# Layer 0 keeps P and V in float32 for PV: the float16 halves of both are taken out

## The chip, the cores and the metric

The kernel runs on all 8 cores of one Trainium2 chip. Every core does the same program on its own share of the rows. The time is the device time of the slowest core in microseconds (us); the median of three runs before the change is 269.3 us (268.4 to 270.49). Five engines work on a core: TensorE (PE in the profile, its loads of stationary operands PEld), VectorE (DVE), ScalarE (ACT), GpSimd (POOL) and SyncE (SP). Each runs its own list of instructions in order and waits on semaphores for the others.

## The reference, cut to what matters

Two layers; each adds attention times the SiLU of a mixture of experts to x. The change is in the attention of layer 0: 16 heads of 8 columns, 512 tokens and one global token, a mask by blocks of 64.

```python
qkv = (xg @ qkv_w.T).reshape(B, N, 3, H, D)
attn = jnp.einsum('bhqd,bhkd->bhqk', q, k) * scale
attn = jnp.where(mask[None, None], attn, -jnp.inf)
attn = jax.nn.softmax(attn, axis=-1)
out = jnp.einsum('bhqk,bhkd->bhqd', attn, v)      # PV
...
gu = jnp.einsum('th,ehn->ten', flat, gate_up_proj) + gate_up_bias
act = (up + 1.0) * glu
down = jnp.einsum('tei,eih->teh', act, down_proj) + down_bias
```

## The kernel before, in words

Layer 0 (`layer0`) is one block in which each engine's program is written out by hand. Its loop runs over `slots`, one for each head n = 0 to 15. It is a pipeline: in slot n, PE makes the scores of head n + 1 (`tensor_scores`, three parts u = 0, 1, 2), the transposed scores of head n with the row maxima subtracted (`tensor_transposed`), and PV of head n - 2 (`tensor_weighted`). From slot 2 on (`LAG0` = 2) each slot also holds one of 16 units of the experts (half an expert): after parts 0 and 1 of the scores PE computes gate and up (`tensor_part`, three matmuls of 512 columns each), and in every second slot from 5 to 13 the down projection of one expert (`tensor_down`, eight float32 matmuls). After the loop PE has the last two units, PV of head 14, two down projections, PV of head 15, the last down projection, then the output projection.

In a slot DVE takes row maxima (`vector_maxima`, three waits on PE), makes gate (L633), the gated product (L659), the clamp of up (L654), the low half of a weight of layer 1 (L1708), in even slots the normalised output of two heads (`vector_normalise`), and in even slots sums an expert (L707). Slots 1, 3 and 5 end with spreads of keys, three on DVE (L386) and one on POOL (L391). ACT takes the exponentials (L522, three pieces per head), tanh, up and splits of weights; POOL multiplies the experts' hidden values (L667, `e_hid`) and makes low halves of weights (L608, `w_gul`).

PE starts the scores of the next head only when DVE has taken all three maxima of the head before, because they share two banks of PSUM; DVE takes them only when PE has made them.

P is float32 (`a_p`, written by ACT's exponential). For PV it was split: ACT copied it to float16 (`a_ph`, L529, 1284 columns), POOL subtracted that from P to get the low half (`a_pl`, L536, 1284 columns). V was split likewise; its high and low halves lay side by side with a column of ones between (17 columns). A head has 15 pairs of a tile of queries and a chunk of keys; each pair had two matmuls: high P times 17 columns, low P times 9. P is the stationary operand: 127 columns for the first tile of queries, 128 for three tiles, one for the last. The normalisation then multiplied the 17 columns by the reciprocal (`a_zu`) and added the two halves.

Of the kernel before, what the change touches and what calls it, by code (L numbers as in the profile page):

```python
# [13 lines left out]
P = 128  # L14
# [11 lines left out]
NT = S // P  # L26
# [257 lines left out]
def project0(nc, m, k, xh, xl, w, q4, kz, v0, bank, x_ready):  # L284
# [16 lines left out]
    s = m.sems("p0", "w_rest w_high w_low made signed used last_made last_signed "  # L301
                     "last_used lasts_ready v_made v_high v_done pool_spread dve_spread")

# [108 lines left out]
    def scalar_values(act):  # L412
        act.wait_ge(s["v_made"], 1)
        nc.scalar.activation(v0[:, :, 0:NT, 0:D0].rearrange("p h t d -> p t h d"),
                             vacc.rearrange("p (t h d) -> p t h d", t=NT, h=H), ACT.Copy
                             ).then_inc(s["v_high"], 1)

    def vector_values(dve):
        dve.wait_ge(s["v_high"], 1)
        nc.vector.tensor_tensor(v0[:, :, 0:NT, D0 + 1:].rearrange("p h t d -> p t h d"),  # L420
                                vacc.rearrange("p (t h d) -> p t h d", t=NT, h=H),
                                v0[:, :, 0:NT, 0:D0].rearrange("p h t d -> p t h d"),
                                ALU.subtract).then_inc(s["v_done"], 1)

    def tensor_keys_ready(pe, n):
# [4 lines left out]
        if n == 0:  # L430
# [5 lines left out]
            "vector_spread": vector_spread, "gpsimd_spread": gpsimd_spread,  # L436
            "scalar_values": scalar_values, "vector_values": vector_values,
            "tensor_keys_ready": tensor_keys_ready, "used": s["used"],
# [3 lines left out]
def attention0(nc, m, k, q4, kz, v0, z0, bank, proj):  # L442
# [16 lines left out]
    zu = m.sb("a0_zu", [P, 2, 2, 5, DV])  # L459
    s = m.sems("a0", "o_preset smax_ready max_taken st_ready exp_done hi_ready lo_ready pv_done "  # L460
                     "r_ready o_taken z_ready")

# [53 lines left out]
    def scalar_exp(act, n, u):  # L516
        g = 3 * n + u
        a, w = BASE[u], (PW - BASE[2] if u == 2 else WIDTH[u])
        act.wait_ge(s["st_ready"], g + 1)
        if u == 0 and n >= 2:  # L520
            act.wait_ge(s["lo_ready"], n - 1)
        nc.scalar.activation(p32[:, n % 2, a:a + w], st[:, g % 2, 0:w], ACT.Exp, scale=scale  # L522
                             ).then_inc(s["exp_done"], 1)

    def scalar_high(act, n):
        act.wait_ge(s["exp_done"], 3 * n + 3)
        if n >= 3:
            act.wait_ge(s["pv_done"], n - 2)
        nc.scalar.activation(ph[:, n % 3, :], p32[:, n % 2, :], ACT.Copy  # L529
                             ).then_inc(s["hi_ready"], 1)  # L530

    def gpsimd_low(pool, n):
        pool.wait_ge(s["hi_ready"], n + 1)
        if n >= 3:
            pool.wait_ge(s["pv_done"], n - 2)
        nc.gpsimd.tensor_tensor(pl[:, n % 3, :], p32[:, n % 2, :], ph[:, n % 3, :], ALU.subtract  # L536
                                ).then_inc(s["lo_ready"], 1)

    def tensor_weighted(pe, n):
        pe.wait_ge(s["lo_ready"], n + 1)  # L540
        if n == 0:
            pe.wait_ge(s["o_preset"], 1)
            pe.wait_ge(proj["v_done"], 2)
        if n % 2 == 0 and n >= 2:
            pe.wait_ge(s["o_taken"], n // 2)
        for qi, (q0, cnt) in enumerate(QT):
            ob = o[0:cnt, n % 2, qi, :]
            for ch in range(qi + 1):
                a = BASE[ch] + q0 - FIRST[ch]
                nc.tensor.matmul(ob, ph[:, n % 3, a:a + cnt], v0[:, n, ch, :],  # L550
                                 start=ch == 0, stop=False)
                ins = nc.tensor.matmul(ob[:, 0:D0 + 1], pl[:, n % 3, a:a + cnt],
                                       v0[:, n, ch, 0:D0 + 1], start=False, stop=ch == qi)
        ins.then_inc(s["pv_done"], 1)

    def vector_preset(dve):

        dve.wait_ge(proj["v_done"], 1)
        nc.vector.memset(o, 1.0).then_inc(s["o_preset"], 1)

    def vector_normalise(dve, j):
# [7 lines left out]
        dve.wait_ge(s["o_taken"], j + 1)  # L569
        parts = zu[:, b].rearrange("p h q d -> p q h d")  # L570
# [3 lines left out]
    return {"tensor_scores": tensor_scores, "vector_maxima": vector_maxima,  # L574
            "tensor_transposed": tensor_transposed, "scalar_exp": scalar_exp,
            "scalar_high": scalar_high, "gpsimd_low": gpsimd_low,
            "tensor_weighted": tensor_weighted, "vector_preset": vector_preset,
# [168 lines left out]
def layer0(nc, m, k, x, w, loaded, later, const_parts):  # L746
# [3 lines left out]
    with ExitStack() as ctx:  # L750
# [55 lines left out]
        def _(pe):  # L806
# [19 lines left out]
            for n in slots:  # L826
# [12 lines left out]
                if n == LAG0 + 1:  # L839
                    pe.wait_ge(proj["v_done"], 2)  # L840
                    route["tensor_turn"](pe)
# [18 lines left out]
        def _(dve):  # L860
# [21 lines left out]
            for n in slots:  # L882
# [3 lines left out]
                for u in range(3):  # L886
# [11 lines left out]
                    if u == 2 and 0 <= unit < UNITS0:  # L898
                        moe["vector_clamp"](dve, unit)
                if n == 0:  # L900
                    proj["vector_values"](dve)
                if n in spread_at:
# [28 lines left out]
        def _(act):  # L931
# [15 lines left out]
            for n in slots:  # L947
                unit = n - LAG0
                for u in range(3):
# [7 lines left out]
                if n < H:  # L957
                    att["scalar_high"](act, n)
                if n == LAG0 + 1:
# [13 lines left out]
        def _(pool):  # L973
# [14 lines left out]
            for n in slots:  # L988
# [7 lines left out]
                if unit % 2 == 0 and -2 <= unit < UNITS0 - 2:  # L996
                    moe["gpsimd_split"](pool, unit // 2 + 1)
                if n < H:
                    att["gpsimd_low"](pool, n)

# [823 lines left out]
```

## Time and profile before

| | |
|---|---|
| median of three runs | 269.3 us |
| the profiled execution, its own span | 267.2 us |
| PE busy | 220.2 us (82%) |
| DVE busy | 228.5 us (86%) |
| ACT busy | 157.3 us (59%) |
| POOL busy | 142.9 us (53%) |
| POOL L536 (low half of P), 16 times | 42.7 us |
| ACT L529 (high half of P), 16 times | 20.4 us |

Layer 0's loop runs from about 27 to 147 us of the span, its tail to 158 us; layer 1 follows and is not touched. A busy PE is one with a matmul in its pipeline; the start of one matmul and the start of the next tell better what each costs, as the ends overlap.

### The profile page before, as it was taken

Reading aid. Unit: us, or ns where it says so; the run is one execution under the profiler, and the core shown is the slowest. Engines: PE = TensorE matmul, PEld = TensorE weight load, DVE = VectorE, ACT = ScalarE, POOL = GpSimd, SP = SyncE. Lnnn points to the kernel's source line nnn. Section 1 sums busy time; section 2 is a strip of 40 time slices with the busy share of each in tenths; the row PEclk is TensorE's granted clock in tenths of the full one; section 3 lists DMA queues with packets and bytes.
Section 4 is the critical chain, followed back from the end, with each engine's and each line's share of the span. In section 5 each row is a group of like instructions: output and inputs, shape, how many; then the busy total and the mean of one; then the engine's idle time right before and its main releaser. Section 6 shows DMA issues by size and latency. Waiting matters only on the chain. (4 is left out here: it accounts for less than half of the span.)

```text
span 267.2 us, 5910 instructions; the slowest of 8 cores (257.1 to 267.2 us)
## 1 busy us (share of the span) xinstructions
PE 220.2 (82%) x2251; PEld 147.0 (55%) x2251; DVE 228.5 (86%) x482; ACT 157.3 (59%) x289; POOL 142.9 (53%) x131
## 2 busy tenths in 40 slices
PE   7399986949979696998698975785899889889882
PEld 2153544536747474666456943343577667667672
DVE  0647789997999999999999977899879999999744
ACT  2133685726666665657384010576489889889851
POOL 5325092847748383757567007016158677586870
PEclk9655997795979798699868899999599999999998
DMA  6930011010101101000389009000000000000000
GB/s 147 244 118 2 1 42 39 1 59 22 59 22 45 37 6 58 22 20 22 56 173 268 4 7 304 4 2 0 0 2 0 2 2 2 2 2 0 2 4 20
DMA packets 11595, 12.20 MB, mean 46 GB/s; under 512 B 616, under 2 KB 9624, under 8 KB 11440
## 3 DMA queue, kind: packets, MB, share of 16 engines
q1 hardware_dynamic: 11424, 11.55, 15.8%
q8 instruction: 18, 0.29, 0.4%
q10 hardware_dynamic: 144, 0.28, 0.4%
q14 instruction: 9, 0.07, 0.1%
HBM read 11.66 MB, written 0.17 MB: 44 GB/s over the span
## 5 line engine op out<-in xcount | busy, mean ns | idle before, releaser
L1138 POOL TENSOR_TENSOR a_pl<-a_p,a_ph 128x1024 f16<-128x1024 f32 (+1 forms) x16 | 33.1, 2067 | 25.4 <-ACT a_ph L1131 25.4
L536 POOL TENSOR_TENSOR a_pl<-a_p,a_ph 128x1284 f16<-128x1284 f32 x16 | 42.7, 2669 | 0.8 <-ACT a_ph L529 0.8
L522 ACT ACTIVATE a_p<-bank 128x512 f32<-128x512 f32 (+2 forms) x48 | 25.0, 522 | 22.0 <-PE bank L511 22.0
L473 PE MATMUL bank<-kz,q 128*128 128x192 f16 (+1 forms) x64 | 20.9, 375 | 18.0 <-DVE a_mx L488 18.0
L488 DVE TENSOR_REDUCE a_mx<-bank 128x1 f16<-128x192 f32 (+1 forms) x64 | 31.5, 531 | 3.8 <-PE bank L473 3.4
L667 POOL TENSOR_TENSOR e_hid<-e_th,e_up 128x512 f32<-128x512 f32 x14 | 17.8, 1271 | 25.0 <-issue 14.5
L1123 ACT ACTIVATE a_p<-bank 128x512 f32<-128x512 f32 x32 | 19.1, 597 | 12.6 <-PE bank L1111 11.8
L511 PEld LDWEIGHTS bank<-moved,a_mx 128*128 128x128 f16 x224 | 19.3, 109 | 8.2 <-issue 3.5
L659 DVE SCALAR_TENSOR_TENSOR e_th<-e_th,e_gate 128x512 f32<-128x512 f32 x16 | 23.8, 1490 | 0.0
L502 PE MATMUL bank<-q,kz 128*128 128x512 f16 (+4 forms) x80 | 23.3, 311 | 0.2 <-DVE a_mx L488 0.2
L511 PE MATMUL bank<-moved,a_mx 128*128 128x128 f16 (+1 forms) x224 | 22.9, 223 | 0.0
L649 ACT ACTIVATE e_th<-e_gate 128x512 f32<-128x512 f32 x16 | 10.0, 627 | 21.4 <-DVE e_gate L633 21.4
L608 POOL TENSOR_TENSOR w_gul<-w_gu,w_guh 128x512 f16<-128x512 f32 x8 | 9.3, 1157 | 24.8 <-ACT w_guh L604 24.8
L473 PEld LDWEIGHTS bank<-kz,q 128*128 128x128 f16 x64 | 6.1, 108 | 27.8 <-DVE a_mx L488 21.2
L529 ACT ACTIVATE a_ph<-a_p 128x1284 f16<-128x1284 f32 x16 | 20.4, 1273 | 0.5
L1080 DVE TENSOR_REDUCE a_mx<-bank 128x1 f16<-128x512 f32 x32 | 20.5, 683 | 0.1
L1070 PE MATMUL bank<-a_k,a_q 128*128 128x512 f16 x32 | 11.0, 398 | 9.2 <-DVE a_k L1061 8.5
L1208 POOL TENSOR_TENSOR e_wl<-w_e,e_wh 128x256 f16<-128x256 f32 x16 | 10.8, 673 | 14.1 <-ACT e_wh L1204 14.1
L693 PE MATMUL bank<-w_down,e_hid 128*128 128x128 f32 x128 | 17.8, 299 | 0.0
L550 PE MATMUL bank<-v,a_ph 128*128 128x17 f16 (+2 forms) x240 | 16.5, 174 | 1.1 <-DVE a_zu L567 1.1
L1110 PE MATMUL bank<-a_q,a_k 128*128 128x256 f16 x64 | 17.1, 282 | 0.1
L1131 ACT ACTIVATE a_ph<-a_p 128x1024 f16<-128x1024 f32 x16 | 16.9, 1056 | 0.4
(214 smaller groups left out, 733.3 us busy)
## 6 DMA issues: line engine op xcount, KB each, us to landing
han<-rb_scratch SPq DMA_DIRECT2D x3, 1024.0 KB, 14.1
w_gu<-in_gu SPq DMA_DIRECT2D x8, 256.0 KB, 3.6
w_late<-in_late SPq DMA_DIRECT2D x16, 128.0 KB, 2.2
w_e<-in_e SPq DMA_DIRECT2D x4, 512.0 KB, 7.3
w_down<-in_down SPq DMA_DIRECT2D x1, 1024.0 KB, 11.1
more<-in_more SPq DMA_DIRECT2D x1, 552.0 KB, 7.0
first<-in_first ACTq DMA_DIRECT2D x1, 269.5 KB, 5.2
x<-in_x SPq DMA_DIRECT2D x1, 256.0 KB, 6.4
```

The lines of the kernel that those rows point to most:

```text
L473: ins = nc.tensor.matmul(flat[:, at:at + w], q4[:, n // G, i * P:(i + 1) * P], kz[:, n, 0:w], start=True, stop=True)
L488: ins = nc.vector.reduce_max(mx[:, n % 2, i:i + 1], flat[:, tile_at[i]:tile_at[i] + SEEN[i]], AXX)
L502: nc.tensor.matmul(ob[:, col:col + WIDTH[ch]], kz[:, n, ch * P:(ch + 1) * P], q4[:, n // G, first - 1:S], start=True, stop=False)
L511: ins = nc.tensor.matmul(ob[:, at:at + w], mx[:, n % 2, i:i + 1].to_broadcast([P, P]), k["neg_id16"][:, P - w:P], start=False, stop=i == N ...
L522: nc.scalar.activation(p32[:, n % 2, a:a + w], st[:, g % 2, 0:w], ACT.Exp, scale=scale).then_inc(s["exp_done"], 1)
L529: nc.scalar.activation(ph[:, n % 3, :], p32[:, n % 2, :], ACT.Copy).then_inc(s["hi_ready"], 1)
L536: nc.gpsimd.tensor_tensor(pl[:, n % 3, :], p32[:, n % 2, :], ph[:, n % 3, :], ALU.subtract).then_inc(s["lo_ready"], 1)
L659: nc.vector.scalar_tensor_tensor(th[:, u % 3, :], th[:, u % 3, :], 1.0, gate[:, u % 3, :], ALU.add, ALU.mult).then_inc(s["glu_done"], 1)
L667: nc.gpsimd.tensor_tensor(hid[:, u % 4, :], th[:, u % 3, :], up[:, u % 3, :], ALU.mult).then_inc(s["hid_done"], 1)
L1080: nc.vector.reduce_max(mx[:, h % 2, i:i + 1], smax[:, i, :], AXX).then_inc(s["max_taken"], 1)
L1123: nc.scalar.activation(p32[:, h % 2, 2 * u:2 * u + 2, :], st[:, u, :].rearrange("p (c n) -> p c n", c=2), ACT.Exp).then_inc(s["exp_done"], 1)
L1138: nc.gpsimd.tensor_tensor(pl[:, h % 2, some], p32[:, h % 2, some], ph[:, h % 2, some], ALU.subtract).then_inc(s["lo_ready"], 1)
```

## The change

P stays float32 and is the stationary operand as it is; V is float32 with 8 columns and the column of ones (9). ACT's copy, POOL's subtraction, two subtractions on DVE that made V's low half, and the addition of the halves are gone. Each of the 15 pairs of a head has one float32 matmul with 9 moving columns. P has three buffers instead of two; the exponential now waits for PV of three heads before instead of for POOL, and PV waits for the exponential itself.

```diff
-        nc.vector.tensor_tensor(v0[0:1, :, NT, D0 + 1:], vlast.rearrange("p (h d) -> p h d", h=H),
-                                v0[0:1, :, NT, 0:D0], ALU.subtract).then_inc(s["v_done"], 1)
...
-    def vector_values(dve):
...
-    DV = 2 * D0 + 1
+    DV = D0 + 1
...
-    p32 = m.sb("a0_p32", [P, 2, PW])
-    ph = m.sb("a0_ph", [P, 3, PW], F16)
-    pl = m.sb("a0_pl", [P, 3, PW], F16)
+    p32 = m.sb("a0_p32", [P, 3, PW])
...
-        if u == 0 and n >= 2:
-            act.wait_ge(s["lo_ready"], n - 1)
+        if u == 0 and n >= 3:
+            act.wait_ge(s["pv_done"], n - 2)
...
-    def scalar_high(act, n):
...
-        nc.scalar.activation(ph[:, n % 3, :], p32[:, n % 2, :], ACT.Copy
-                             ).then_inc(s["hi_ready"], 1)
-
-    def gpsimd_low(pool, n):
...
-        nc.gpsimd.tensor_tensor(pl[:, n % 3, :], p32[:, n % 2, :], ph[:, n % 3, :], ALU.subtract
-                                ).then_inc(s["lo_ready"], 1)
...
-        pe.wait_ge(s["lo_ready"], n + 1)
+        pe.wait_ge(s["exp_done"], 3 * n + 3)
...
-                nc.tensor.matmul(ob, ph[:, n % 3, a:a + cnt], v0[:, n, ch, :],
-                                 start=ch == 0, stop=False)
-                ins = nc.tensor.matmul(ob[:, 0:D0 + 1], pl[:, n % 3, a:a + cnt],
-                                       v0[:, n, ch, 0:D0 + 1], start=False, stop=ch == qi)
+                ins = nc.tensor.matmul(ob, p32[:, n % 3, a:a + cnt], v0[:, n, ch, :],
+                                       start=ch == 0, stop=ch == qi)
...
-        nc.vector.tensor_tensor(zu[:, b], o, r[:, b].unsqueeze(3).to_broadcast(
-            [P, 2, 5, DV]), ALU.mult).then_inc(s["o_taken"], 1)
...
-        nc.vector.tensor_tensor(z0[:, :, 2 * j:2 * j + 2, :], parts[:, :, :, 0:D0],
-                                parts[:, :, :, D0 + 1:], ALU.add).then_inc(s["z_ready"], 1)
+        nc.vector.tensor_tensor(z0[:, :, 2 * j:2 * j + 2, :],
+                                o[:, :, :, 0:D0].rearrange("p h q d -> p q h d"),
+                                r[:, b].rearrange("p h q -> p q h").unsqueeze(3).to_broadcast(
+                                    [P, 5, 2, D0]), ALU.mult).then_inc(s["z_ready"], 1)
...
-        v0 = m.sb("v0", [P, H, 5, 2 * D0 + 1], F16)
+        v0 = m.sb("v0", [P, H, 5, D0 + 1])
```

On PE, in a slot that holds a down projection, this stood between the transposed scores (`a_mx`) and that projection before; `v` is V, and the two P halves alternate (the rows of the first and last pairs):

```order
L511 MATMUL bank<-moved,a_mx 128x1
L550 MATMUL bank<-v,a_ph 127x17
L552 MATMUL bank<-v,a_pl 127x9
L550 MATMUL bank<-v,a_ph 128x17
L552 MATMUL bank<-v,a_pl 128x9
...
L550 MATMUL bank<-v,a_ph 1x17
L552 MATMUL bank<-v,a_pl 1x9
L693 MATMUL bank<-w_down,e_hid 128x128 x8
```

The same place in the changed kernel (`a_p` is the float32 P):

```order
L498 MATMUL bank<-moved,a_mx 128x1
L524 MATMUL bank<-v,a_p 127x9
L524 MATMUL bank<-v,a_p 128x9 x9
L524 MATMUL bank<-v,a_p 1x9 x5
L662 MATMUL bank<-w_down,e_hid 128x128 x8
```

Thirty matmuls of a head have become 15, at the same place of PE's order; the rows around them have not moved.

On POOL, in the middle of the loop of slots, this stood before:

```order
L667 TENSOR_TENSOR e_hid<-e_th,e_up 128x512
L608 TENSOR_TENSOR w_gul<-w_gu,w_guh 128x512
L536 TENSOR_TENSOR a_pl<-a_p,a_ph 128x1284
L667 TENSOR_TENSOR e_hid<-e_th,e_up 128x512
L536 TENSOR_TENSOR a_pl<-a_p,a_ph 128x1284
```

And this stands there now:

```order
L636 TENSOR_TENSOR e_hid<-e_th,e_up 128x512 x2
L577 TENSOR_TENSOR w_gul<-w_gu,w_guh 128x512
L636 TENSOR_TENSOR e_hid<-e_th,e_up 128x512 x2
```

The subtraction is out of every slot; POOL goes from one product of the experts to the next, and to the low half of a weight in every second slot.

## Rows read from the trace of the kernel before

**Rows 1.** Windows: us; busy us of PE, PEld, DVE, ACT, POOL; clock; DMA share, GB/s

```profile
27.07:36.22 9.15, 8.69 (x70) 4.74 (x68) 6.91 (x13) 6.96 (x13) 2.26 (x2) 1.00 0.00 1
36.22:62.07 25.85, 18.36 (x198) 12.24 (x198) 25.41 (x52) 15.22 (x25) 15.57 (x9) 0.83 0.12 37
62.07:119.33 57.26, 50.24 (x562) 34.40 (x561) 54.46 (x90) 34.52 (x60) 36.58 (x21) 0.84 0.11 33
119.33:152.70 33.37, 28.89 (x317) 21.80 (x318) 32.67 (x57) 17.65 (x30) 18.39 (x11) 0.85 0.46 105
```

**Rows 2.** Timeline of DVE: start us, us, instruction, xcount

```profile
80.47 2.54 DVE L659 SCALAR_TENSOR_TENSOR e_th<-e_th,e_gate 128x512 f32<-128x512 f32 x1
84.63 2.85 DVE L654 TENSOR_SCALAR e_up<-e_up 128x512 f32<-128x512 f32 x1
```

**Rows 3.** Timeline of POOL

```profile
84.38 2.82 POOL L536 TENSOR_TENSOR a_pl<-a_p,a_ph 128x1284 f16<-128x1284 f32 x1
```

**Rows 4.** Single lines of DVE: xcount, shortest/median/longest ns, first and last start

```profile
L659 DVE SCALAR_TENSOR_TENSOR e_th<-e_th,e_gate x16: 674/681/2995, 48.2 to 148.4; 128x512 f32<-128x512 f32 x16
L654 DVE TENSOR_SCALAR e_up<-e_up x16: 410/416/2847, 44.7 to 148.1; 128x512 f32<-128x512 f32 x16
L386 DVE TENSOR_SCALAR kz<-p_k,first x12: 340/862/2733, 18.4 to 72.8; 128x512 f16<-128x512 f16 x12
```

**Rows 5.** Timeline of DVE between 36 and 62 us

```profile
37.97 4.01 DVE L386 TENSOR_SCALAR kz<-p_k,first 128x512 f16<-128x512 f16 x3
...
48.23 2.90 DVE L659 SCALAR_TENSOR_TENSOR e_th<-e_th,e_gate 128x512 f32<-128x512 f32 x1
...
53.93 3.23 DVE L386 TENSOR_SCALAR kz<-p_k,first 128x512 f16<-128x512 f16 x3
```

**Rows 6.** Timeline of PE: idle before, and whom it waited for, in brackets

```profile
81.96 0.20 PE L550 MATMUL bank<-v,a_ph 128*127 128x17 f16 x1
...
82.08 0.17 PE L550 MATMUL bank<-v,a_ph 128*128 128x17 f16 x1
82.10 0.17 PE L552 MATMUL bank<-v,a_pl 128*128 128x9 f16 x1
...
82.92 2.05 PE L693 MATMUL bank<-w_down,e_hid 128*128 128x128 f32 x16
84.81 0.38 PE L473 MATMUL bank<-kz,q 128*128 128x192 f16 x2
...
88.98 0.39 PE L473 MATMUL bank<-kz,q 128*128 128x512 f16 x1 [1.45 <-DVE a_mx L488]
...
89.67 0.20 PE L550 MATMUL bank<-v,a_ph 128*127 128x17 f16 x1
...
119.58 0.39 PE L473 MATMUL bank<-kz,q 128*128 128x192 f16 x2 [0.66 <-DVE a_mx L488]
...
122.16 0.39 PE L473 MATMUL bank<-kz,q 128*128 128x512 f16 x1
```

**Rows 7.** PE's loads, float32, moving 128 columns: timeline, and its group (mean ns)

```profile
154.13 0.97 PEld L794 LDWEIGHTS bank<-more,zts 128*128 128x128 f32 x8 [0.77 <-ACT zts L969]
...
L794 PEld LDWEIGHTS bank<-more,zts 128*128 128x128 f32 x8 | 1.0, 191 | 0.8 <-ACT zts L969 0.8
```

**Rows 8.** Windows, PE alone: us, busy (x), granted clock, DMA share, GB/s

```profile
92.00:94.00 2.00, 2.00 (x9) 0.50 0.21 66
...
120.00:122.00 2.00, 2.00 (x19) 1.00 0.20 66
```

**Rows 9.** Timeline of PE at the start of two slots that begin after a wait

```profile
77.09 0.55 PE L473 MATMUL bank<-kz,q 128*128 128x192 f16 x2 [0.75 <-DVE a_mx L488]
...
81.28 0.38 PE L473 MATMUL bank<-kz,q 128*128 128x512 f16 x1
...
91.37 0.61 PE L473 MATMUL bank<-kz,q 128*128 128x192 f16 x2 [0.65 <-DVE a_mx L488]
...
95.32 0.38 PE L473 MATMUL bank<-kz,q 128*128 128x512 f16 x1
```

More of the change, by code:

```diff
@@ L301, in project0 @@
     s = m.sems("p0", "w_rest w_high w_low made signed used last_made last_signed "
-                     "last_used lasts_ready v_made v_high v_done pool_spread dve_spread")
+                     "last_used lasts_ready v_made v_done pool_spread dve_spread")
     def copies(n):
@@ L415, in scalar_values @@
                              vacc.rearrange("p (t h d) -> p t h d", t=NT, h=H), ACT.Copy
-                             ).then_inc(s["v_high"], 1)
-    def vector_values(dve):
[L419 to L423, printed above, removed]
+                             ).then_inc(s["v_done"], 1)
     def tensor_keys_ready(pe, n):
@@ L436, in project0 @@
             "vector_spread": vector_spread, "gpsimd_spread": gpsimd_spread,
-            "scalar_values": scalar_values, "vector_values": vector_values,
+            "scalar_values": scalar_values, "last_signed": s["last_signed"],
             "tensor_keys_ready": tensor_keys_ready, "used": s["used"],
@@ L454, in attention0 @@
     mx = m.sb("a0_mx", [P, 2, NT], F16)
-    p32 = m.sb("a0_p32", [P, 2, PW])
-    ph = m.sb("a0_ph", [P, 3, PW], F16)
-    pl = m.sb("a0_pl", [P, 3, PW], F16)
+    p32 = m.sb("a0_p32", [P, 3, PW])
     r = m.sb("a0_r", [P, 2, 2, 5])
-    zu = m.sb("a0_zu", [P, 2, 2, 5, DV])
-    s = m.sems("a0", "o_preset smax_ready max_taken st_ready exp_done hi_ready lo_ready pv_done "
-                     "r_ready o_taken z_ready")
+    s = m.sems("a0", "o_preset smax_ready max_taken st_ready exp_done pv_done r_ready z_ready")
     def tensor_scores(pe, n, u):
@@ L519, in scalar_exp @@
         act.wait_ge(s["st_ready"], g + 1)
-        if u == 0 and n >= 2:
-            act.wait_ge(s["lo_ready"], n - 1)
-        nc.scalar.activation(p32[:, n % 2, a:a + w], st[:, g % 2, 0:w], ACT.Exp, scale=scale
+        if u == 0 and n >= 3:
+            act.wait_ge(s["pv_done"], n - 2)
+        nc.scalar.activation(p32[:, n % 3, a:a + w], st[:, g % 2, 0:w], ACT.Exp, scale=scale
                              ).then_inc(s["exp_done"], 1)
-    def scalar_high(act, n):
-        act.wait_ge(s["exp_done"], 3 * n + 3)
-        if n >= 3:
-            act.wait_ge(s["pv_done"], n - 2)
-        nc.scalar.activation(ph[:, n % 3, :], p32[:, n % 2, :], ACT.Copy
-                             ).then_inc(s["hi_ready"], 1)
-    def gpsimd_low(pool, n):
-        pool.wait_ge(s["hi_ready"], n + 1)
-        if n >= 3:
-            pool.wait_ge(s["pv_done"], n - 2)
-        nc.gpsimd.tensor_tensor(pl[:, n % 3, :], p32[:, n % 2, :], ph[:, n % 3, :], ALU.subtract
-                                ).then_inc(s["lo_ready"], 1)
     def tensor_weighted(pe, n):
-        pe.wait_ge(s["lo_ready"], n + 1)
+        pe.wait_ge(s["exp_done"], 3 * n + 3)
         if n == 0:
             pe.wait_ge(s["o_preset"], 1)
-            pe.wait_ge(proj["v_done"], 2)
+            pe.wait_ge(proj["v_done"], 1)
+            pe.wait_ge(proj["last_signed"], 1)
         if n % 2 == 0 and n >= 2:
-            pe.wait_ge(s["o_taken"], n // 2)
+            pe.wait_ge(s["z_ready"], n // 2)
         for qi, (q0, cnt) in enumerate(QT):
@@ L549, in tensor_weighted @@
                 a = BASE[ch] + q0 - FIRST[ch]
-                nc.tensor.matmul(ob, ph[:, n % 3, a:a + cnt], v0[:, n, ch, :],
-                                 start=ch == 0, stop=False)
-                ins = nc.tensor.matmul(ob[:, 0:D0 + 1], pl[:, n % 3, a:a + cnt],
-                                       v0[:, n, ch, 0:D0 + 1], start=False, stop=ch == qi)
+                ins = nc.tensor.matmul(ob, p32[:, n % 3, a:a + cnt], v0[:, n, ch, :],
+                                       start=ch == 0, stop=ch == qi)
         ins.then_inc(s["pv_done"], 1)
     def vector_preset(dve):
-        dve.wait_ge(proj["v_done"], 1)
+        dve.wait_ge(proj["last_signed"], 1)
         nc.vector.memset(o, 1.0).then_inc(s["o_preset"], 1)
@@ L566, in vector_normalise @@
         dve.wait_ge(s["r_ready"], j + 1)
-        nc.vector.tensor_tensor(zu[:, b], o, r[:, b].unsqueeze(3).to_broadcast(
-            [P, 2, 5, DV]), ALU.mult).then_inc(s["o_taken"], 1)
-        dve.wait_ge(s["o_taken"], j + 1)
-        parts = zu[:, b].rearrange("p h q d -> p q h d")
-        nc.vector.tensor_tensor(z0[:, :, 2 * j:2 * j + 2, :], parts[:, :, :, 0:D0],
-                                parts[:, :, :, D0 + 1:], ALU.add).then_inc(s["z_ready"], 1)
+        nc.vector.tensor_tensor(z0[:, :, 2 * j:2 * j + 2, :],
+                                o[:, :, :, 0:D0].rearrange("p h q d -> p q h d"),
+                                r[:, b].rearrange("p h q -> p q h").unsqueeze(3).to_broadcast(
+                                    [P, 5, 2, D0]), ALU.mult).then_inc(s["z_ready"], 1)
     return {"tensor_scores": tensor_scores, "vector_maxima": vector_maxima,
             "tensor_transposed": tensor_transposed, "scalar_exp": scalar_exp,
-            "scalar_high": scalar_high, "gpsimd_low": gpsimd_low,
             "tensor_weighted": tensor_weighted, "vector_preset": vector_preset,
@@ L839, in _ @@
                 if n == LAG0 + 1:
-                    pe.wait_ge(proj["v_done"], 2)
+                    pe.wait_ge(proj["v_done"], 1)
                     route["tensor_turn"](pe)
@@ L899, in _ @@
                         moe["vector_clamp"](dve, unit)
-                if n == 0:
-                    proj["vector_values"](dve)
                 if n in spread_at:
@@ L956, in _ @@
                         moe["scalar_up"](act, unit)
-                if n < H:
-                    att["scalar_high"](act, n)
                 if n == LAG0 + 1:
@@ L997, in _ @@
                     moe["gpsimd_split"](pool, unit // 2 + 1)
-                if n < H:
-                    att["gpsimd_low"](pool, n)
 def attention1(nc, m, k, xh, xl, w, han, z1, bank, v_done):
```

## Prediction, made before the changed kernel ran

> **What bounds the kernel now.** I read the stages of layer 0 first, then DVE's timeline, then PE's. In the three stages from slot 2 on DVE is busy for 25.41 of 25.85 us, 54.46 of 57.26 and 32.67 of 33.37 [rows 1]: these stages go at DVE's pace, and PE is the one that waits, for DVE's maxima: 1.45 us ahead of part 2 of one slot [rows 6], 0.65 us ahead of the next [rows 9].
>
> But DVE's busy time is not all work. The product L659 takes 0.68 us as a rule and the clamp L654 0.42 us [rows 4]; in the pair of slots from 78 to 92 us they took 2.54 and 2.85 us [rows 2]. The long clamp ends when POOL's low half of P ends: that ran from 84.38 to 87.20 us, the clamp from 84.63 to 87.48 [rows 2, 3]. So some operations of DVE stand still while POOL runs. A pair of slots loses (2.54 - 0.68) + (2.85 - 0.42) = 4.3 us of DVE to the low half; between 36 and 62 us three spreads of keys took 4.01 and again 3.23 us instead of 3 x 0.34, and a product 2.90 us [rows 4, 5].
>
> **What the change takes away.** POOL's subtraction leaves, and with it DVE's standing still: 4 x 4.3 = 17.2 us in slots 5 to 12, about 54.5 - 17 = 37 us of DVE left there; between 36 and 62 us it is 3.0 + 2.2 + 2.2 = 7.4 us. POOL's other operations stay (the products, the low halves of weights, the spreads) and will catch DVE at other places; I leave 2.4 us of the 7.4 to them, an estimate, as a spread on POOL stands beside each three on DVE. ACT loses 16 copies, DVE a few short operations. These cost and bring nothing by themselves in slots 5 to 12 if DVE no longer sets the pace. That hangs on PE.
>
> **What it puts on PE.** Now a head has 15 float32 matmuls. The eight of a down projection appear as 16 in the trace [rows 6], so a float32 matmul is two passes, and a head keeps 30 pairs of load and matmul. Before, PV of a head took from 81.96 to 82.92, 0.96 us: 10 of its pairs have one stationary column, and those with 128 float16 columns come 0.02 us apart (82.08, 82.10) [rows 6]. Not so where the stationary operand has 127 columns: two of these took 0.12 us (81.96 to 82.08), 0.06 each. For a float32 load of 128 columns I have two rows, both with 128 moving columns: eight loads in 0.97 us, the last of which takes 0.19, so (0.97 - 0.19) / 7 = 0.111 us apart [rows 7], and 16 passes from 82.92 to 84.81, 0.118 us apart [rows 6]. Moving only 9 columns could make them closer, if the moving side sets this spacing. Bounds: 0.06 us below (the 127-column load), 0.118 above. I take 0.111, because the load itself, at 191 ns [rows 7], shows the length; PV moves too few columns to be the limit. The ten with one column keep the 0.02 to 0.03 of before. So PV of a head takes 20 x 0.111 + 10 x 0.025 + 0.08 for its ends = 2.55 us, 1.59 us more than before; at 0.06 it would be 1.55.
>
> **The sum, stage by stage, against the span of 267.2 us.** PE's pieces at the higher of its two clock levels: parts 0 and 1 of a slot with their expert matmuls 2.58 us (119.58 to 122.16), part 2 0.69 (88.98 to 89.67), a down projection 1.89 (82.92 to 84.81) [rows 6].
>
> Slots 5 to 12 (62.07 to 119.33, 57.26 us): eight slots at 3.27, four down projections at 1.89, eight PVs at 2.55: 26.2 + 7.6 + 20.4 = 54.2 us of PE, well above DVE's 37. So PE becomes the bound, with hardly a wait: I add 1 us. It gets 3.1 us below 57.26 before the clock is counted.
>
> The clock: the same matmuls at the lower level (1.2 GHz for 2.4) take longer: parts 0 and 1 took 4.19 us (77.09 to 81.28) and 3.95 (91.37 to 95.32) [rows 9] for 2.58, so 1.5 us more for a fall on average. The mean granted clock of this stage, 0.84 [rows 1], is 0.16 / 0.5 x 57.26 = 18 us at the lower level; over the four pairs of slots that is 4.6 us a pair, 2.3 us of work if PE was busy throughout. I take 1.7 us for a fall. When does it come? Ahead of the fall that the window from 92 us shows [rows 8] PE had waited 1.45 us, done part 2 (0.69) and a PV of 0.96, and waited 0.65 [rows 6, 9]: 3.1 us of waits and PV. Ahead of 119.58 it had a PV and a wait of 0.66 [rows 6], 1.6 us, and the clock stayed at 1.00 [rows 8]. The new PV, which loads far more than it multiplies, is 2.55 us long without any wait: between the two. Whether it counts like a wait no row shows; the bounds are no fall and a fall at each PV. I take a fall at every second PV, as often as before: four here, 6.8 us. Together 54.2 + 1 + 6.8 = 62.0, **4.7 us more** than before.
>
> Slots 2 to 4 (25.85 us): PE has three more 1.59 us, 4.8, but was idle for 25.85 - 18.36 = 7.5 us [rows 1], so they fit into its waits; DVE gets 7.4 - 2.4 = 5 us shorter. One or two falls of 1.7 us come as before. I take **3.5 us less**, between nothing and 5.
>
> Slots 0 and 1 (9.15 us): ACT loses its copy ahead of the next exponentials; no PV yet. **1 us less**, between 0 and 1.5.
>
> From slot 13 to the end of the last down projection (119.33 to 152.70, 33.37 us): two full slots at 3.27, slot 15 without scores of a next head about 2.5 and the last two units 1.3 each (estimates: the expert matmuls have about half the columns of the 2.58), four down projections 7.6, five PVs 12.8: 32.0, plus 2.5 falls, 4.3, plus 1 us of waits, less 0.5 because DVE has summed all but the last expert by then: 36.8, **3.4 us more**.
>
> Sum: +4.7 - 3.5 - 1 + 3.4 = +3.6, a span of 270.8 us. The median of the runs stands 2.1 us above the profiled span, so 272.9; PE's waits may be less than the 2 us I gave, so I say **272 us**, about 1% slower. One per cent is about what a measurement of this kernel can tell from no change.
>
> **Rivals.**
>
> *The clock holds.* PE no longer waits in slots 5 to 12, and a PV is not idle: a load or a matmul is always under way. Then the falls go: 6.8 + 4.3 us, and about 1.5 in slots 2 to 4: 272.9 - 12.6 = 260 us, faster. For it: the fall at 92 us had waits before it [rows 6, 9]. Against it: also a PV, a third as long as the new one. The Trainium skill says in "TensorE: Matmul & The Clock Gate", section "Why this matters for your kernels", that long gaps in which PE idles between bursts of matmuls are what drops the clock; by that rule this rival holds, for there would be none. The trace agrees in so far as waits stand ahead of the fall, but they were short, and no row shows a long PV without one. I give this rival 0.18.
>
> *The clock falls at every PV.* Each slot has a PV: twice as many falls, 13.6 us for 6.8 in slots 5 to 12, 4.3 more in the tail and 1.5 in slots 2 to 4, so 272.9 + 6.8 + 4.3 + 1.5 = 285 us. For it: 2.55 us is nearer to 3.1 than to 1.6. Against it: between two PVs lie 3.3 to 5.2 us of dense matmuls. 0.14.
>
> *The loads are short.* At 0.06 us apart PV takes 1.55 us: slots 5 to 12 have 46.2 us of PE and 1 of waits, and 1.55 us is below the 1.6 that kept the clock. Then -10 there, -6 in the tail (32.0 - 5.0 + 0.5 for 33.4), -5 and -1 at the start: 267.2 - 22 + 2.1 = 247 us. Against it stand the 191 ns of the load. 0.08.
>
> *It does nothing,* the PVs filling what PE waited and DVE's gain lost in other collisions with POOL, would give 269 us and is within the main case. Against it: DVE has 17 us to lose in slots 5 to 12 before it sets the pace again.
>
> **Chances.** The main case, a fall at about every second PV, 0.60: 265 to 279, a seventh of it below 266.6 and somewhat more than a third from there to 272; the clock holds 0.18 (256 to 267); every PV 0.14 (279 to 288); short loads 0.08 (243 to 252). Faster by over 1%: 0.08 + 0.16 + 0.08 = 0.32; within 1%: 0.22 + 0.02 = 0.24; slower: 0.30 + 0.14 = 0.44. The range 257 to 283 leaves out the short loads and the ends of the second and third case, under 2 in 10.
>
> **What would show it.** After the change PE's timeline should have PV of a head at 2.4 to 2.7 us, its loads 0.11 us apart; PE's waits for DVE's maxima in slots 5 to 12 nearly gone; DVE's L659 and L654 near 0.68 and 0.42 us and DVE's busy share in that stage down to about two thirds; and the granted clock of that stage near 0.85. Wrong I would be by spacing: 0.01 us per load is 0.2 us a PV, 3.2 us in all; and by the falls: each one more or less is 1.7 us. If PE still waits for DVE, the standing still has another cause than the low half of P.

## The result, and the profile after

The changed kernel takes 274.9 us (median of five runs, 272.9 to 276.4) against 269.3 for the kernel before in the same session (five runs, 268.4 to 272.1): 1.026 times as long, 95% interval 1.021 to 1.031. It is slower. The profiled execution of the changed kernel has a span of 271.1 us on its slowest core, core 0; the one of before had 267.2. That execution ranks as slow, since the cores of one die are longer at a lower clock than those of the other, but a core of the other die fell as they did, and an execution that ranks as fast has cores from 250.1 to 271.3 us.

The stages of layer 0 on that core, cut at the same places as [rows 1] (columns as there):

```profile
27.15:36.30 9.15, 8.70 (x70) 4.74 (x68) 5.96 (x12) 5.97 (x12) 2.15 (x2) 1.00 0.00 0
36.30:59.31 23.01, 22.19 (x197) 16.54 (x198) 17.61 (x51) 11.10 (x23) 6.21 (x5) 0.85 0.15 48
59.31:120.45 61.14, 61.14 (x557) 48.74 (x557) 40.14 (x92) 25.52 (x52) 15.82 (x13) 0.89 0.10 29
120.45:155.48 35.03, 35.03 (x325) 29.02 (x324) 21.39 (x50) 11.61 (x23) 6.64 (x6) 0.91 0.46 99
```

Slots 0 and 1 are as long as before (9.15). Slots 2 to 4 are 2.8 us shorter (5.1 to 6.6 on cores 1 to 6, each against itself before). Slots 5 to 12 are 3.9 us longer, and PE is busy in all of their 61.14 us, where it was busy in 50.24 of 57.26; DVE fell from 54.46 us to 40.14. The tail is 1.7 us longer, and layer 1 behind it, which the change doesn't touch, 1.1. Together that is the 3.9 us by which the span grew.

Single lines of DVE and PEld on that core (columns as in [rows 4]; L628 was L659, L623 was L654; L524 is PV):

```profile
L628 DVE SCALAR_TENSOR_TENSOR e_th<-e_th,e_gate x16: 681/682/687, 46.3 to 145.5; 128x512 f32<-128x512 f32 x16
L623 DVE TENSOR_SCALAR e_up<-e_up x16: 412/415/1265, 41.6 to 145.2; 128x512 f32<-128x512 f32 x16
L524 PEld LDWEIGHTS bank<-v,a_p x480: 79/192/272, 40.5 to 152.3; 128*128 128x128 f32 x96, 128*1 128x1 f32 x48, 128*127 128x127 f32 x16
```

DVE's product no longer stands still at all (longest 687 ns; 2995 in [rows 4]). PE is the bound, and what it does there is the same on every core. But the cores are not equally fast. Their spans and mean clocks (four of eight):

```profile
core 0: 271.1 us, clock 0.895
...
core 3: 269.8 us, clock 0.899
...
core 5: 256.8 us, clock 0.960
core 6: 256.3 us, clock 0.960
```

Slots 5 to 12 of core 5 and of core 3, the same work:

```profile
53.66:108.24 54.58, 54.58 (x557) 44.69 (x557) 40.89 (x92) 25.06 (x52) 15.97 (x13) 1.00 0.10 33
```

```profile
56.82:125.09 68.27, 68.27 (x556) 53.32 (x556) 40.21 (x92) 25.91 (x52) 15.79 (x13) 0.79 0.08 26
```

Both have PE busy all the time; core 5 keeps the higher level throughout, core 3 has a granted clock of 0.79. A pair of slots is 54.58 / 4 = 13.6 us on the one and 68.27 / 4 = 17.1 on the other. Cores 5, 6 and 7 stay up in this stage, cores 1 to 4 lose the clock as core 3 does, and core 0 falls four times in its first half and then not at all. Before the change the eight cores took 56.1 to 57.3 us for these slots; now three take 54.6, four 68.2 or 68.3, and core 0 61.1. Core 0 is the slowest all the same, because from slot 13 on it needs 150.7 us, core 3 only 144.7. In other executions it is other cores: core 0 took 250.1 us at a mean clock of 0.98 in another, in which core 1 took 271.3. The time is always that of the slowest of eight, so it hardly shows that some have 15 to 21 us to spare.

One pair of slots on the two cores. Timeline of PE on core 3, with the granted clock of two stretches (us, busy, clock, DMA share, GB/s):

```profile
62.56 2.70 PE L524 MATMUL bank<-v,a_p 128*127 128x9 f32 x30
65.20 3.66 PE L662 MATMUL bank<-w_down,e_hid 128*128 128x128 f32 x16
68.70 0.38 PE L460 MATMUL bank<-kz,q 128*128 128x192 f16 x2
```

```profile
65.50:68.50 3.00, 3.00 (x15) 0.50 0.23 85
...
75.50:78.00 2.50, 2.50 (x13) 0.50 0.00 0
```

and on core 5, for PV and what follows it:

```profile
64.91 2.70 PE L524 MATMUL bank<-v,a_p 128*127 128x9 f32 x30
67.55 0.39 PE L460 MATMUL bank<-kz,q 128*128 128x192 f16 x2
...
73.43 2.05 PE L662 MATMUL bank<-w_down,e_hid 128*128 128x128 f32 x16
75.32 0.38 PE L460 MATMUL bank<-kz,q 128*128 128x192 f16 x2
```

A PV takes 67.55 - 64.91 = 2.64 us. On core 3 the lower level comes behind it, without any wait of PE in front: the down projection takes 68.70 - 65.20 = 3.50 us instead of 1.89. Core 5 runs the same order at 1.00.

### The profile page after: what moved, and what is told of

The parts are those of the page before. It is cut to its first block and busy times, and to the rows that moved or that the text cites. A ratio compares the mean times of both kernels' runs of the same rounds, so it can differ in the third digit from the quotient of the medians.

```text
span 271.1 us, 5842 instructions; the slowest of 8 cores (256.3 to 271.1 us)
## 1 busy us (share of the span) xinstructions
PE 243.5 (90%) x2251; PEld 175.0 (65%) x2251; DVE 194.2 (72%) x472; ACT 137.1 (51%) x273; POOL 100.7 (37%) x115
## 5 line engine op out<-in xcount | busy, mean ns | idle before, releaser
L524 PE MATMUL bank<-v,a_p 128*128 128x9 f32 (+2 forms) x480 | 43.2, 228 | 0.0
L524 PEld LDWEIGHTS bank<-v,a_p 128*128 128x128 f32 (+2 forms) x480 | 41.7, 155 | 0.5
L498 PEld LDWEIGHTS bank<-moved,a_mx 128*128 128x128 f16 x224 | 17.7, 101 | 7.0 <-issue 1.8
L489 PE MATMUL bank<-q,kz 128*128 128x512 f16 (+4 forms) x80 | 21.3, 287 | 0.0
L498 PE MATMUL bank<-moved,a_mx 128*128 128x128 f16 (+1 forms) x224 | 20.9, 211 | 0.0
L1041 DVE TENSOR_REDUCE a_mx<-bank 128x1 f16<-128x512 f32 x32 | 20.5, 683 | 0.0
L662 PE MATMUL bank<-w_down,e_hid 128*128 128x128 f32 x128 | 20.4, 328 | 0.0
L602 DVE TENSOR_SCALAR e_gate<-bank,more 128x512 f32<-128x512 f32 x16 | 12.0, 751 | 9.9 <-PE bank L111 9.9
L662 PEld LDWEIGHTS bank<-w_down,e_hid 128*128 128x128 f32 x128 | 18.8, 234 | 0.3
L1071 PE MATMUL bank<-a_q,a_k 128*128 128x256 f16 x64 | 17.1, 282 | 0.1
L1072 PE MATMUL bank<-a_q,a_k 128*128 128x256 f16 x64 | 17.1, 282 | 0.0
L118 PE MATMUL bank<-idle 128*128 128x512 f16 x47 | 14.4, 462 | 2.0 <-POOL idle L939 1.3
```

The costliest lines, as they stand in the source:

```text
L489: nc.tensor.matmul(ob[:, col:col + WIDTH[ch]], kz[:, n, ch * P:(ch + 1) * P], q4[:, n // G, first - 1:S], start=True, stop=False)
L498: ins = nc.tensor.matmul(ob[:, at:at + w], mx[:, n % 2, i:i + 1].to_broadcast([P, P]), k["neg_id16"][:, P - w:P], start=False, stop=i == N ...
L524: ins = nc.tensor.matmul(ob, p32[:, n % 3, a:a + cnt], v0[:, n, ch, :], start=ch == 0, stop=ch == qi)
L662: ins = nc.tensor.matmul(out[:, i * C:(i + 1) * C], hid[:, (2 * e + half) % 4, i * P:(i + 1) * P], w["down"][:, e, half, :], start=half == ...
L1041: nc.vector.reduce_max(mx[:, h % 2, i:i + 1], smax[:, i, :], AXX).then_inc(s["max_taken"], 1)
L1071: nc.tensor.matmul(ob, k2[:, h % 3, keys], q2[:, h % 3, :], start=True, stop=False)
```

## The experiments

Unless another is named, the kernel changed is the one after. All times are medians; ratios are to the kernel before.

**PV in three pieces.** PV's tiles of queries are spread over the slot: two behind part 0, one behind part 1, two behind part 2.

```diff
-                if 2 <= n < H + 2:
-                    att["tensor_weighted"](pe, n - 2)
+                    if 2 <= n < H + 2:
+                        att["tensor_weighted"](pe, n - 2, ((0, 1), (2,), (3, 4))[u])
```

> The changed kernel with the same 15 float32 matmuls of a head, but in three pieces: two tiles of queries after part 0 of a slot, one after part 1, two after part 2 (and likewise in the tail, between the last expert matmuls and down projections). Theory (the clock falls because a PV of 2.6 us stands in one piece): no core falls in slots 5 to 12, all cores go at the 13.6 us per pair of slots that cores 5 and 6 of the changed kernel show, their spans are 254 to 258 us, and the slowest gives 257 to 261 us. Rival (the loads of float32 P are simply 1.6 us more work per head on PE, wherever they stand, and the falls come of something else): 272 to 277 us, spans spread as in the changed kernel.

265.0 us, ratio 0.983 (0.974 to 0.992): faster than before, but short of what was expected. From slot 6 on no core falls any more before the tail. Slots 4 and 5 are what is left ahead of it: four of eight cores fell there. The windows are slot 5 and the two slots behind it on core 1 (which fell), and slot 5 on core 7:

```profile
56.58:70.63 14.05, 14.05 (x79) 11.32 (x79) 5.94 (x14) 3.09 (x6) 2.26 (x2) 0.50 0.09 28
70.63:83.93 13.30, 13.30 (x138) 10.93 (x137) 9.42 (x22) 6.48 (x13) 3.70 (x3) 0.96 0.09 24
```

```profile
51.00:58.60 7.60, 7.60 (x79) 6.44 (x79) 6.14 (x14) 2.98 (x6) 2.54 (x3) 1.00 0.11 34
```

Once up, the spread program stays up at 13.3 us a pair, as far as the tail. Once down, it stays down longer than the kernel after in slots 5 to 12: core 1 spent all of slot 5 at 0.50.

**GpSimd's work put back.** A subtraction of POOL of the old size in each slot, on buffers that nothing else uses.

```diff
+        nc.gpsimd.tensor_tensor(spare_l[:], spare[:], spare_h[:], ALU.subtract
+                                ).then_inc(s["spare_done"], 1)
```

> The changed kernel with POOL's old subtraction put back on buffers that nobody uses, one per slot, 1284 columns, after the exponential of the head; nobody waits for it. Theory (POOL's long operation makes DVE stand still, and in the changed kernel DVE has slack for it): DVE's product and clamp take 2.5 to 3 us again in most slots, DVE needs about 14 us per pair of slots against PE's 13.6, so PE waits again and the time is 276 to 286 us. Rival 1 (PE alone sets the time now, DVE's slack covers it all): within 1% of the changed kernel, 273 to 277 us. Rival 2 (the long operations of DVE had another cause than POOL): DVE's product stays at 0.68 us and the time at 273 to 277 us.

279.5 us, ratio 1.033 (1.020 to 1.045): in the theory's range, but not by its way. DVE, on core 1, stands still for it again (timelines of POOL and of DVE):

```profile
78.88 2.80 POOL L540 TENSOR_TENSOR a_spare_l<-a_spare,a_spare_h 128x1284 f16<-128x1284 f32 x1
```

```profile
79.13 2.84 DVE L639 TENSOR_SCALAR e_up<-e_up 128x512 f32<-128x512 f32 x1
81.89 0.21 DVE L552 RECIPROCAL a_r<-bank 128x10 f32<-128x10 f32 x1
```

Nothing needs this subtraction, so the clamp of 2.84 us shows the standing still without a dependency. It is not most slots, as the theory had it: of the 19 products, clamps and spreads of DVE in slots 5 to 12, one to five a core take over 1.5 us (none in the kernel after). Nor does PE wait there: it is busy throughout on every core, and these slots take 54.6 to 67.9 us, as in the kernel after (54.6 to 68.3). The time went into slots 2 to 4, where DVE still matters: 25.6 to 28.1 us a core against 19.9 to 23.2.

**The kernel before without the low half.** POOL's subtraction is taken out of the kernel before and the second matmul reads the high half again, so the low half of P is left out of the result; ACT's copy and PV's 30 matmuls stay.

```diff
-                ins = nc.tensor.matmul(ob[:, 0:D0 + 1], pl[:, n % 3, a:a + cnt],
+                ins = nc.tensor.matmul(ob[:, 0:D0 + 1], ph[:, n % 3, a:a + cnt],
...
-                if n < H:
-                    att["gpsimd_low"](pool, n)
```

> The kernel before without POOL's subtraction: the second matmul of each pair reads the high half of P again, so the low half of P is left out of the output; PE does the same number of matmuls and loads, ACT still makes the high half. This is what the change takes away from POOL, with nothing added to PE. Theory (DVE stands still for POOL, and DVE sets the pace before): DVE gets 17 us shorter in slots 5 to 12 and some 13 us elsewhere, PE becomes the bound at about 42 us there, the time is 242 to 250 us. Rival (DVE's long operations have another cause, or the gain is lost in collisions with POOL's other operations): 264 to 270 us.

238.9 us (233.9 to 240.3) with 269.1 for before: about 30 us, 11%, for POOL's 16 subtractions, a little more than the theory had (242 to 250). Slots 5 to 12 take 41.7 us on seven cores, PE busy for 41.3 of them, as the theory had it. A pair of slots on core 1, and DVE's product on core 6:

```profile
64.52:74.84 10.32, 10.32 (x142) 7.87 (x141) 9.88 (x25) 8.82 (x17) 3.69 (x3) 1.00 0.20 54
```

```profile
L659 DVE SCALAR_TENSOR_TENSOR e_th<-e_th,e_gate x16: 674/681/1184, 44.3 to 115.1; 128x512 f32<-128x512 f32 x16
```

So the prediction's reading of [rows 2, 3] holds: slots 5 to 12 became 15 us shorter and slots 2 to 4 nine, where it had reckoned 17.2 and 7.4 us of standing still. With that went PE's waits and the falls behind them. A rival is that PV had waited for the low half itself. It did not: all waits of PE in slots 5 to 12 of the kernel before (us in total, times, longest) are for DVE's maxima.

```profile
PE bank L473 <- DVE a_mx L488: 6.6, 6, 1.8
```

The change had those 30 us to gain and spent them on PE.

**Two PVs in a row.** The PVs of two heads together, in every second slot, with four buffers for P.

```diff
-                if 2 <= n < H + 2:
-                    att["tensor_weighted"](pe, n - 2)
+                if n % 2 == 1 and n >= 3:
+                    att["tensor_weighted"](pe, n - 3)
+                    att["tensor_weighted"](pe, n - 2)
```

> The changed kernel with PV of two heads one after the other in every second slot (slots 3, 5 to 15) instead of one in each; P has four buffers for it; the same matmuls in all. Theory (the length of the piece makes the clock fall): a piece of 5.2 us makes it fall in every pair of slots on every core, part of the second PV runs at the lower level too, so the cores' spans come close together and the slowest gives 278 to 292 us; no core stays at a clock of 0.96. Rival (where PV stands does not matter, only its work): 272 to 277 us and cores as far apart as in the changed kernel.

289.7 us, ratio 1.078 (1.068 to 1.088). Now every core falls in every pair (the spans go from 277.4 to 286.2 us); a pair on core 1:

```profile
70.88:88.89 18.01, 17.25 (x142) 14.41 (x141) 9.57 (x22) 6.38 (x13) 3.75 (x3) 0.78 0.10 31
```

The work is the same as in the kernel after; only its place has changed. With the first experiment this brackets the cause: a pair of slots with the same loads takes 13.3 us with PV spread (core 7 there), 18.0 with PV bunched.

**The low half on VectorE.** The kernel before, with the subtraction made by DVE one slot later.

```diff
-        nc.gpsimd.tensor_tensor(pl[:, n % 3, :], p32[:, n % 2, :], ph[:, n % 3, :], ALU.subtract
+        nc.vector.tensor_tensor(pl[:, n % 3, :], p32[:, n % 2, :], ph[:, n % 3, :], ALU.subtract
```

> The kernel before with the low half of P made by VectorE instead of GpSimd, one slot after its head (behind the maxima of part 1); PV keeps both halves. With the low half left out a pair of slots took 10.3 us and VectorE set it. Theory: what the low half cost before was VectorE standing still for GpSimd, not the subtraction; done by VectorE itself it adds twice 1.5 to 2.8 us to a pair (from the late weight's low half, 0.63 us for 256 elements, and the product, 0.68 us for 512), 13.3 to 15.9 us, so 250 to 265 us in all, under the 269 of before. Rival: the two halves are dear whoever makes them, since VectorE then is the bound all through: 268 us or more.

266.8 us, ratio 0.995 (0.991 to 0.999), between the theory's range and the rival's. The rival was nearer, and my theory failed: the subtraction costs DVE about as much as standing still did. (Its premise that VectorE set the 10.3 us of a pair without the low half was a misreading: PE is busy for all of the 10.32 us above, DVE for 9.88.) Its line, and eight slots on core 0:

```profile
L536 DVE TENSOR_TENSOR a_pl<-a_p,a_ph x16: 1477/2300/2314, 34.4 to 140.5; 128x1284 f16<-128x1284 f32 x16
```

```profile
59.33:118.23 58.90, 47.82 (x560) 33.72 (x560) 58.01 (x101) 35.73 (x60) 16.83 (x14) 0.88 0.11 33
```

In eight slots that is 8 x 2.3 = 18.4 us of DVE, which is again busy for 58.0 of 58.9 us. Why it takes 2.3 us in the loop, and about 1.5 in two slots at either end, was not looked into.

**Spread only from slot 7 on.** As the first, with PV whole in slots 2 to 6.

```diff
-                    if 2 <= n < H + 2:
+                    if 7 <= n < H + 2:
...
+                if 2 <= n < 7:
+                    att["tensor_weighted"](pe, n - 2)
```

> The changed kernel with PV whole at the slot's end up to slot 6 and in three pieces (behind parts 0, 1 and 2) from slot 7 on. Theory: spreading keeps the clock up once it is up, and the long stretches at the lower level that the first version of it had in slots 4 and 5 came from spreading too early; the slowest core then ends at 250 to 262 us. Rival: the cores fall to the lower level in slots 4 and 5 with PV whole as well, since TensorE waits there: 263 to 270 us as with the spread from the start.

267.0 us (261.7 to 277.3), ratio 0.984 (0.976 to 0.992). The time hardly tells the two apart; the trace shows the rival's falls: cores fall in slots 4 and 5 with PV whole as well. Core 0 came back up in slot 6, fell once more behind the whole PV of that slot, and stayed down when the pieces began (its slots 5 to 8, and PE ahead of and behind that fall; the same L109 took 0.38 us in slot 6):

```profile
55.99:67.60 11.61, 11.61 (x79) 8.85 (x79) 6.43 (x14) 3.06 (x6) 2.27 (x2) 0.65 0.12 34
67.60:73.48 5.88, 5.88 (x59) 4.69 (x59) 4.88 (x12) 3.39 (x7) 2.23 (x2) 0.99 0.02 4
73.48:86.76 13.28, 13.28 (x87) 11.12 (x86) 4.85 (x12) 3.09 (x6) 1.54 (x2) 0.54 0.13 40
```

```profile
71.08 2.70 PE L526 MATMUL bank<-v,a_p 128*127 128x9 f32 x30
...
74.63 0.63 PE L109 MATMUL bank<-xh,w_gul 128*128 128x512 f16 x1
```

**PV away from the down projection.** PV whole, behind part 0.

```diff
-                if 2 <= n < H + 2:
-                    att["tensor_weighted"](pe, n - 2)
+                    if u == 0 and 2 <= n < H + 2:
+                        att["tensor_weighted"](pe, n - 2)
```

> The changed kernel with PV whole, but behind part 0 of its slot instead of at its end, so that in the slots with a down-projection a gate or up product lies between the two. Theory: on the cores that lose the clock it is PV and the down-projection in a row that does it (slots of 10.7 to 11.0 us with a down-projection, 5.9 to 6.2 without); apart, pairs of 13.3 to 13.9 us on all cores and 256 to 266 us. Rival: each PV of 2.66 us is enough by itself: pairs of 16 us or more on some cores and 270 to 280 us.

271.7 us, ratio 1.015 (1.010 to 1.020): some better than the kernel after (1.026), but as the rival had it. A pair of slots on core 1 and one on core 0:

```profile
72.21:88.65 16.44, 16.32 (x142) 12.67 (x141) 9.31 (x23) 6.59 (x13) 3.68 (x3) 0.81 0.12 33
```

```profile
73.78:87.83 14.05, 13.61 (x142) 11.25 (x141) 9.40 (x22) 6.16 (x13) 3.69 (x3) 1.00 0.07 21
```

A PV of 2.6 us is enough by itself on some cores; it needs no down projection behind it.

**The wait in slot 4 taken away.** The spread kernel; in the slot where PE waited 1.03 us for the normalised sums, the first piece comes one part later.

```diff
-                        att["tensor_weighted"](pe, n - 2, ((0, 1), (2,), (3, 4))[u])
+                        tiles = ((), (0, 1, 2), (3, 4)) if n == 4 else ((0, 1), (2,), (3, 4))
+                        att["tensor_weighted"](pe, n - 2, tiles[u])
```

> The spread kernel (PV in three pieces behind parts 0, 1 and 2), but in the third slot that has a PV the first piece stands behind part 1 and holds three tiles (part 0 has none): there TensorE waited 1.03 us for the normalised sums of the first pair of heads, whose bank the piece writes, and four of eight cores fell to the lower level within 5 us of it and stayed there for 13.7 to 20.5 us. Theory: that one wait is what starts the fall, and the rest of the spread kernel keeps the clock; without it the slot takes 7.0 us instead of 8.1 on all cores, none or one falls there, and the slowest core ends at 250 to 258 us. Rival: the stretch around it (three float32 pieces, the routing bias and the narrow mask products) is thin enough to lose the clock by itself; some cores still fall, and the time stays at 261 to 267 us.

265.8 us, ratio 0.983 (0.970 to 0.996), as the rival had it. The wait is gone, yet five of eight cores fell, each 0.1 to 0.4 us into the bias of the routing, which stands behind the last piece of PV (core 1 here). The other three ran the same row and kept the clock. The clock of the 3 us ahead and behind:

```profile
47.71 1.36 PE L526 MATMUL bank<-v,a_p 128*128 128x9 f32 x18
49.00 1.97 PE L268 MATMUL bank<-rows,g_cts 8*128 8x128 f32 x8
```

```profile
46.00:49.00 3.00, 3.00 (x40) 1.00 0.03 8
49.50:52.50 3.00, 3.00 (x15) 0.50 0.14 44
```

That row was the next thing to move.

**The routing bias moved.** As the last, with the bias behind part 0 of its slot, where no piece of PV stands.

```diff
+                    if u == 0 and n == LAG0 + 2:
+                        loaded["rows"](pe)
+                        route["tensor_bias"](pe)
...
-                if n == LAG0 + 2:
-                    loaded["rows"](pe)
-                    route["tensor_bias"](pe)
```

> The spread kernel with its first piece of the third slot behind part 1 (three tiles there, two behind part 2), and the routing bias (eight float32 products of 8 rows, 1.15 us), which stood at that slot's end right behind the last piece of PV, moved behind part 0. In the version without that move every core that fell was in the bias when it fell: a piece of 1.36 us and the bias make a thin row of 2.5 us, as long as a whole PV. Theory: the length of such a row decides; with none over 2.1 us in slots 2 to 5 no core falls there, slot 5 takes 7.6 us instead of 14.05 on all cores, and only the tail still differs (25 to 32 us from the last slot to the turn): 251 to 262 us. Rival: thin work of this slot altogether is too much, wherever it stands: some cores still have a slot of 13 to 14 us, 261 to 268 us.

258.2 us, ratio 0.961 (0.953 to 0.968). No core falls in slots 2 to 15 of the profiled execution. Slot 5 and the pair behind it on core 1; slot 5 takes 7.6 us on all eight:

```profile
56.08:63.68 7.60, 7.60 (x86) 6.52 (x85) 6.19 (x15) 3.42 (x8) 3.42 (x3) 1.00 0.14 41
63.68:76.98 13.30, 13.30 (x142) 11.21 (x141) 9.41 (x22) 6.49 (x13) 3.69 (x3) 1.00 0.16 49
```

The numbers are the theory's. Its wording, that the length of such a row decides, goes too far: in the same kernel a piece of PV and a down projection stand in a row for 3.2 us, and the clock stays up (core 1):

```profile
60.74 1.37 PE L526 MATMUL bank<-v,a_p 128*128 128x9 f32 x18
62.03 2.05 PE L665 MATMUL bank<-w_down,e_hid 128*128 128x128 f32 x16
```

```profile
61.90:64.10 2.20, 2.20 (x27) 1.00 0.43 126
```

The down projection moves 128 columns of 128 rows for a load, the bias 128 of 8 rows, PV 9. What tells the bias from the down projection was not tried, nor is it known why three cores kept the clock with the bias in its old place.

**The tail whole again.** As the last, with the two last PVs of the tail in one piece each.

```diff
-            att["tensor_weighted"](pe, H - 2, (2, 3, 4))
-            moe["tensor_down"](pe, E0 - 3, loaded["down"])
-            att["tensor_weighted"](pe, H - 1, (0, 1, 2))
...
+            att["tensor_weighted"](pe, H - 2)
+            for e in (E0 - 3, E0 - 2):
+                moe["tensor_down"](pe, e, loaded["down"])
+            att["tensor_weighted"](pe, H - 1)
```

> As the one with the routing bias moved, but with the changed kernel's tail: both last PVs whole, the first behind the last unit's two parts, the second behind two down-projections. Theory: in the tail two PVs and three down-projections follow each other with nothing dense between, whether PV is cut or not, and where they are cut across the down-projections the lower level lasted up to 17.1 us; with both whole the changed kernel's cores took 26.9 to 28.0 us from the last slot's start to the turn, against 24.8 to 32.4 with pieces. The slowest core then gains what it lost by pieces: 250 to 258 us, under the other. Rival: the tail is as long either way on the slowest core, within 2 us of the other version.

257.5 us, ratio 0.958 (0.945 to 0.971): within 2 us of the last one, as the rival had it, so the tail is not settled by this. Its median is the lowest of the kernels that keep all of P, though not clear of the last one's: 4% under the kernel before and 17 us under the one after, with the same float32 matmuls. In the profiled execution its cores lie within 5 us of each other:

```profile
core 2: 252.3 us, clock 0.966
...
core 5: 247.4 us, clock 0.979
```

## Why the prediction was right, and where it was wrong

It said 272 us, slower, and it was 274.9. The way of the slowdown was foreseen: PE becomes the bound, and the clock falls on top. That the falls added up as forecast was luck. Step by step:

- **DVE stands still for the low half of P.** Right; shown by the kernel without the low half and by the subtraction put back. DVE's time in slots 5 to 12 was put at 37 us and is 40.1: the pair that it was read from had two long operations, while the eight slots had six on that core and not eight.
- **PE becomes the bound.** Right. I gave it 1 us of waits; it has none there.
- **The price of PV.** 2.55 us was worked out from the loads of [rows 7], 2.64 measured, the load 192 ns long as in that row. The lower bound, a spacing of 0.06 us from the 127-column load, fell, and with it the rival of short loads (247 us). The Trainium skill says in "TensorE: Matmul & The Clock Gate", section "Weight-path perf modes — Fast Weight Load (FWL) and DoubleRow", that the fast load is taken for 128 weights that are not FP32. The trace agrees: float16 matmuls with a load of 128 columns each are 0.02 us apart [rows 6], float32 ones 0.11.
- **PE's sum without falls.** 54.2 and 1 of waits said, 54.58 measured on core 5.
- **The price of a fall.** 1.7 us said; the eight stretches of core 3 at the lower level cost 68.27 - 54.58 = 13.7 us, 1.7 each.
- **A fall at every second PV.** This step failed as a description, and its sum came close by luck: 6.8 us said, 61.14 - 54.58 = 6.6 on the slowest core. No core falls at every second PV throughout. Three have none in slots 5 to 12 (the rival "the clock holds"), four lose 13.7 us, which is the 13.6 of the rival "a fall at every PV", and core 0 did the one and then the other. I treated as a rate what is a choice between two rhythms, made by each core in each execution, as the spans of 250.1 to 274.6 us over cores and executions suggest. Eight cores draw, and the slowest counts: a good chance that a core holds the clock is of little use to the time. One reading behind this step was off too: of the last wait that was counted ahead of the fall at 92 us most came after it (the granted clock is 1.00 from 89.6 to 90.6 us and on the mean 0.65 from 90.6 to 91.3), so about 2.5 us of waits and PV stood ahead and not 3.1. The new PV was not between the two cases but beside the one that fell.
- **The rival that the clock holds.** Long gaps of an idle PE did not decide here: PE has no gap in slots 5 to 12, and core 3 fell behind every PV. The Trainium skill, "TensorE: Matmul & The Clock Gate", section "Why this matters for your kernels", has such gaps drop the clock; by that rule the time would have been 260 us. The measurement decides.
- **The other stages.** Slots 2 to 4: 3.5 us less said, 2.8 measured between the slowest cores, more on most others. Slots 0 and 1: 1 us less said, nothing came; ACT's copy had not held anything up there. Tail: 3.4 us more said, 1.7 measured. I gave layer 1 no difference, and it had 1.1 us; where that came from is open.

What the sum left out: I took PV's place, whole at the slot's end, as given. The same loads in three pieces in the loop, and one bias moved, bring the time to 257.5 us: 17 us of the float32 PV's price lay in where it stood.

## What to carry to other kernels

Ask of a group of matmuls not only how long it takes but where it stands: a PE that never waits can lose its clock as if it had, here on some cores behind a PV of 2.64 us that mostly loads. Try such a stretch in pieces between dense matmuls instead of in one row, and look at all cores, since the slowest one sets the time and may not be the typical one. And price an operation on a side engine by what stands still beside it: here POOL's subtraction, 16 times, was worth 30 us.

## What the runs showed of the hardware that was not expected

The clock falls with TensorE busy throughout: 0.50 from 65.5 to 68.5 us on core 3, right behind a PV of 2.64 us, and the same order of instructions keeps 1.00 on core 5. The clock records of all twelve traces hold 0.50 and 1.00 and nothing else, so a mean such as 0.79 is time at the lower level. Why a core keeps to the one rhythm or the other was not found; the programs are the same.

Coming back up differs with what is run. With whole PVs at the slot's end the cores of the kernel after were back within 6.8 us in slots 5 to 12. With PV in pieces, the cores of the first experiment that fell in slots 4 and 5 stayed at 0.50 for 13.7 to 20.5 us, one of them for a whole slot of 14.05, with PE busy throughout that slot. A whole PV is no safeguard: with PV behind part 0 core 0 stayed down for 20.5 us. What decides the way back was not isolated.

VectorE's standing still looks like a stop and not like a slowdown: the clamp of 0.42 us took 2.84 beside an unrelated subtraction of POOL that began 0.25 us ahead of it and ended 0.29 us before it. The Trainium skill, "SBUF — State Buffer", section "Who interferes with whom", calls the pair of ports that both engines use an exclusive lock, so that the later one fully blocks; the two rows agree with it, as do [rows 2, 3]. Not every operation of VectorE is held: beside another of these subtractions (core 7, from 83.53 us) the reciprocal took its usual 0.22 us.
